# Four tiny reads of the late input tensors, issued by ScalarE first

### What does this kernel compute?

```python
def reference(x, WQ, WK, WV, WO, gamma, beta, router_w, router_bias, up, gate, down, sh_gate, sh_up, sh_down):
    h = layernorm(x)
    Q, K, V = rotate(h @ WQ), rotate(h @ WK), h @ WV
    R = ((Q @ K.T) * decay_mask) @ V                      # per head, causal
    x = x + layernorm(group_norm(R, gamma, beta) @ WO)
    h = layernorm(x)
    combine = scatter(softmax(top_2(h @ router_w.T + router_bias)))
    hidden = silu(h @ gate) * (h @ up)                    # 16 experts, 64 wide
    y = sum_over_experts(combine * (hidden @ down)) + (silu(h @ sh_gate.T) * (h @ sh_up.T)) @ sh_down.T
    return x + layernorm(y)
```

### Which lines change?

ScalarE issues four transfers before its table load. Each reads 16 rows (every eighth row) of one late tensor, 4 numbers (16 bytes) of each row, into a tile of its own, `early`, that nothing reads. One semaphore counts them, and SyncE waits for it at the very end, after the stores.

```diff
@@ STAGES
     act="""
-        sqrt_table.0 take_w.0 take_w.1 take_v.0.0 x_eps.0 take_v_ps x_shift.0 take_v.0.1 x_spread_act.1 take_v.1.0
+        touch sqrt_table.0 take_w.0 take_w.1 take_v.0.0 x_eps.0 take_v_ps x_shift.0 take_v.0.1 x_spread_act.1 take_v.1.0
@@ build
         scrap = sb("scrap", [P, 3])
+        early = sb("early", [P // 8, 4 * 4])
...
-                "high_act", "high_dve")
+                "high_act", "high_dve", "touched")
@@ def _(sp)
             sp.wait_ge(sems["stored"], upto("stored", B - 1))
+            sp.wait_ge(sems["touched"], 4 * 16)
@@ def _(act)
+            def touch():
+
+                for i, src in enumerate((third_in, gates, ups, downs)):
+                    rows = src.rearrange("(a eighth) c -> a eighth c", eighth=8)
+                    act.dma_start(early[:, i * 4:i * 4 + 4], rows[:, i, 0:4]).then_inc(sems["touched"], 16)
```

More of the change, by code:

```diff
@@ L756, in silu @@
                 activate(sil[n][:, :], bank_gate[(b * UNITS + n) % 2][:, 0:N], ACT.Silu).then_inc(sems["sil_done"], 1)
-            run(dict(sqrt_table=sqrt_table, silu_table=silu_table, take_w=take_w, take_qt=take_qt, take_inter=take_inter, take_k=take_k, take_v=take_v,
+            run(dict(touch=touch, sqrt_table=sqrt_table, silu_table=silu_table, take_w=take_w, take_qt=take_qt, take_inter=take_inter, take_k=take_k, take_v=take_v,
                      x_shift=x_shift, x_spread_act=x_spread_act, x_eps=x_eps,
```

### What did one profiled run look like?

The page is one execution under the profiler, slowest core; times in us unless marked ns, Lnnn a source line. Parts: engine busy times, 40 slices in busy tenths (PEclk is TensorE's granted clock), DMA queues, the critical chain, the costliest instruction groups (busy, mean ns, idle before and its releaser), DMA issues.

```text
span 56.2 us, 1151 instructions; the slowest of 8 cores (55.5 to 56.2 us)
## 1 busy us (share of the span) xinstructions
PE 48.1 (86%) x318; PEld 40.8 (73%) x318; DVE 37.4 (67%) x129; ACT 32.5 (58%) x104; POOL 37.5 (67%) x64
## 2 busy tenths in 40 slices
PE   1999999999879965759999999999999999999000
PEld 1997978563633640739799998999999999999000
DVE  0355979999999999996844982493203368637920
ACT  4601074069746569826998967857588446691200
POOL 5874729949999996097029699746997779590000
PEclk9999999999999999999999999999999999999985
DMA  0499799970000000000000000000000000000211
GB/s 0 154 251 96 189 285 309 305 269 13 0 0 0 17 0 0 0 0 6 0 0 0 0 0 0 6 12 0 0 0 0 0 0 0 0 0 0 96 36 61
DMA packets 1158, 2.96 MB, mean 53 GB/s; under 512 B 128, under 2 KB 384, under 8 KB 1152
## 3 DMA queue, kind: packets, MB, share of 16 engines
q1 hardware_dynamic: 1152, 2.89, 18.3%
HBM read 2.63 MB, written 0.26 MB: 51 GB/s over the span
## 4 chain that ended last, share of the span: by engine, by line
PE 65%; DVE 22%; issue 5%; DVEq 1%; POOL 1%; ACT 1%; ACTq 0%; POOLq 0%
PE state L594 7%; PE state L418 7%; DVE ret_sb L874 4%; PE state L583 4%; DVE qs L860 4%; PE state L526 4%; PE state L527 4%; PE state L528 4%; PE bank_v L594 4%; PE bank_k L448 3%; PE bank_q L526 2%; PE bank_q L448 2%; PE state L469 2%; DVE bank_v L874 2%; PE bank_k L526 2%
## 5 line engine op out<-in xcount | busy, mean ns | idle before, releaser
L750 ACT ACTIVATE cbc<-state 128x256 f32<-128x256 f32 x16 | 6.1, 383 | 4.5 <-PE state L583 4.4
L770 POOL TENSOR_TENSOR kv<-qk,v 128x512 f32<-128x512 f32 x7 | 7.3, 1067 | 1.5 <-ACT v L649 1.4
L469 PE MATMUL state<-kv,upto_now 128*128 128x512 f32 x16 | 7.9, 601 | 0.3 <-POOL kv L770 0.3
L1127 POOL TENSOR_TENSOR part<-sil,cbc 128x256 f32<-128x256 f32 x8 | 5.9, 737 | 1.8 <-ACT cbc L750 1.8
L1127 POOL TENSOR_TENSOR hid<-part,cbc 128x256 f32<-128x256 f32 x8 | 5.7, 732 | 0.4 <-ACT cbc L750 0.2
L594 PE MATMUL state<-w_down,hid 128*128 128x128 f32 x36 | 5.9, 275 | 0.0
L526 PE MATMUL state<-xm_hi,w_up 128*128 128x256 f32 x18 | 5.7, 315 | 0.0
L968 DVE TENSOR_TENSOR hid<-state,part 128x256 f32<-128x256 f32 x8 | 3.4, 422 | 3.4 <-POOL part L1127 1.5
L860 DVE TENSOR_TENSOR qs<-state,qk 128x512 f32<-128x512 f32 x8 | 5.4, 674 | 0.0
L583 PE MATMUL state<-comb_t,sel 128*128 128x256 f32 x16 | 5.3, 332 | 0.0
L418 PE MATMUL state<-zeros 128*128 128x128 f32 x18 | 4.1, 398 | 1.2 <-POOL zeros L1006 1.2
(11 more groups left out here) (191 smaller groups left out, 148.1 us busy)
## 6 DMA issues: line engine op xcount, KB each, us to landing
g_in<-in_gates SPq DMA_DIRECT2D x1, 584.0 KB, 8.0
u_in<-in_ups SPq DMA_DIRECT2D x1, 576.0 KB, 9.4
w_down<-in_downs SPq DMA_DIRECT2D x1, 576.0 KB, 10.3
third<-in_third SPq DMA_DIRECT2D x1, 320.0 KB, 6.5
second<-in_second SPq DMA_DIRECT2D x1, 257.0 KB, 3.6
first<-in_first SPq DMA_DIRECT2D x1, 256.0 KB, 2.7
result<-x SPq DMA_DIRECT2D x2, 128.0 KB, 2.2
```

Of the source, the lines that this page charges most:

```text
L469: mm(state[r][:, half(h)], upto_now[:, :], kv[b][r][h][:, :], start=True, stop=True).then_inc(sems["pre_ps"], 1)
L770: return engine.tensor_tensor(kv[b][r][h][:, :].rearrange("p (h v u) -> p h v u", v=DH, u=DH), k.unsqueeze(2).broadcast_to([P, HH, DH, DH] ...
L1127: tt(dst[:, :], other[:, :], cbc[n - 1][:, :], ALU.mult).then_inc(weight_used(b, n)[0], 1)
```

### How fast was the old version?

| | us |
|---|---|
| median of 3 runs (57.86 to 58.82) | 57.92 |
| the profiled execution, its own time | 58.1 |
| its span on the slowest core (55.5 to 56.2 over the cores) | 56.2 |
| TensorE busy | 48.1 |
| VectorE busy | 37.4 |
| GpSimd busy | 37.5 |
| ScalarE busy | 32.5 |

### Did it help?

The kernel now needs 1.1% less time.

The changed kernel takes 57.22 us (median of 7 runs, 57.14 to 58.19) against 57.87 us before in the same comparison (57.77 to 58.82); the ratio is 0.9894, 95% interval 0.9867 to 0.9922. That is 0.65 us less. Core 0 had the same mean clock in both profiles, 0.998.

What follows compares the result with a forecast made beforehand. The prediction took the arrival of `third` to bound the first 9 us. 57.92 us less 0.5 us for its earlier landing, with the added issues costing nothing, gave 57.4 us, range 56.9 to 58.2 us.

Steps and rivals of the forecast that it cites:

- What bounds the kernel at its start: First 9 us: arrival of `third` bounds; VectorE and TensorE go on at 8.38 and 8.40 us after 0.95 and 0.78 us idle.
- The dip in the transfer rate: While late tensors load: slices of 308, 137, 186, 310 GB/s; two low ones lose 416 KB, about 1.3 us.
- the first access to the late tensors: At the loads: may cause part of the dip; tiny reads ahead recover half, landing `third` 0.65 us earlier.
- The 0.5 us of the sum: Start of kernel: gain taken from `third` landing 0.65 us earlier, at most 0.8 us usable, GpSimd's outer products holding some.
- The cost on ScalarE: ScalarE's start: four issues, about 0.42 us each, 1.7 us in all; table load ends near 3.8 us, costing nothing.
- The other side: First loads: dip has another cause; tiny transfers delay `first`, `second`, `third` by half a microsecond, passed on in full, 58.4 us.

### Why was the prediction right in its number and wrong in its reason?

**The measured outcome and its main cause.** The kernel became 0.65 us faster, 57.22 us against 57.87 us. The cores' spans became shorter because four more instructions at the start of ScalarE's program took away a pause of 0.31 us ahead of its last two square roots of the heads. With the four transfers kept and ScalarE's instructions back in their old places, by leaving out four waits that repeat earlier ones, the pause was back (0.37 us from a wait instruction to the square root behind it instead of 0.06 us), the mean span of the eight cores was 55.70 us as before (55.71 us), and the ratio was 1.0032 (0.9981 to 1.0083). With four tiny activations in place of the transfers, the pause was gone and the mean span was 55.35 us, against 55.37 us for the changed kernel.

**How 0.31 us becomes the result.** With both kernels on one chip the mean span of the cores was 55.37 us instead of 55.71 us, 0.34 us less; the pause accounts for 0.31 us of it. The time of the kernel is that of its slowest core, and there the longest span fell by 0.43 us on the mean, from 56.09 to 55.66 us; what it fell beyond the 0.34 us is within the scatter. Above that, the part of the time that lies outside the longest span was 1.78 us (1.72 us in the first measurement) against 1.91 us. This second part is measured, but its cause is open, and the 0.65 us are not fully accounted for.

With the pause gone and no transfers, the time outside was 2.27 us with one added activation and 2.58 us with four, and the ratios were 1.0014 and 0.9996; with the transfers and the old places it was 1.89 us. That reads as if the new places alone gave their gain back outside the spans, but it is not shown. Over every execution, times of 2.4 us or more outside the spans came in 15 of 54 of the kernel before, nearly all of them left out of these means, in 13 of 24 with activations, mostly kept, and in none of 53 with transfers. Whether the activations add such executions, whether the transfers prevent them, and what they are is open: no run moved ScalarE's instructions by wait instructions alone, without a transfer or an activation.

**What bounds the kernel at its start.** The prediction said that `third` is waited for, with 0.95 and 0.78 us of idle time ahead of it on VectorE and TensorE. The trace of core 0 showed that and it stands for that execution. As a place for a gain it was overrated: on the changed kernel's core 0 `third` landed 1.1 us sooner after its issue and TensorE began on it 0.03 us sooner, as `second` had landed later, 4.0 instead of 3.0 us after its issue, and TensorE then waited for VectorE. How early each load lands on a core differs from run to run by more than the change could bring.

**The dip in the transfer rate.** This step failed. The prediction took half of a dip worth 1.3 us for the first access to the late tensors. Four transfers that touched only `first` and `second` gave a mean span of 55.23 us, as short as with `third` alone touched (55.36 us) or the other three alone (55.36 us); the kernel before has 55.74 us. The dip was shallow, 217 and 221 GB/s, in an execution with no tiny transfer, and deep, 137 and 186, in the one that the prediction read. `third` landed on the mean of the cores at 7.39 to 7.71 us in the three kernels without tiny transfers and at 7.17 to 7.69 us in the eight executions with them. One profiled execution was taken for a fixed property of the kernel. The Trainium skill, page "DMA: Bandwidth & Descriptors", section "Issuing engines are not separate DMA queues", says that transfers started by different engines run on the same 16 DMA engines and interleave; the runs here agree in so far as a second issuing engine brought no measurable gain (ratio 1.0032).

**The 0.5 us of the sum.** It was near the measured 0.65 us by accident. The term that it was meant for, the tensor `third` landing earlier, is with the transfers alone not distinguishable from zero (ratio 1.0032). What the runs showed in its place, the pause of 0.31 us and 0.1 to 0.2 us outside the spans, was not in the sum.

**The cost on ScalarE.** This held: the four issues took 0.41 to 0.44 us each, the table load ran from 2.66 to 3.94 us, and the first real activation still had to wait 0.58 us for TensorE. What was missed is that an added instruction can have an effect by the place that it takes, too, here more than 20 us later. The other side, transfers that hold up the loads and give 58.4 us, did not show.

**What the pause is** stays open. It goes with the places in ScalarE's program and not with data or a moment: it came between 24.6 and 26.0 us on the different cores, always ahead of record 59 (counted from 0) where that is the square root behind its wait. With every instruction one place further, record 59 is the wait instruction, where ScalarE idles anyway. With four places, as in the changed kernel, it is another activation, and that begins 0.03 us behind the end of the one before it: so place 59 by itself brings no pause that is seen, and a delay there may be hidden behind the work that still runs.

A late fetch of instructions is the main suspect. Every core of all eleven profiled executions has one transfer of 8 KB of instructions between 22 and 27 us. In the two kernels with the pause it begins 0.64 to 0.95 us after the delayed square root, and in the nine executions without the pause 1.5 to 1.9 us before that square root. It moves with the pause, but as it begins after it, it is not what was waited for, and the trace does not tell which engine it is for. No transfer of instructions begins within the pause on any core. The Trainium skill, page "Runtime: NRT & Kernel Launch", section "Instruction fetch mechanics", says that each engine's instructions are fetched in blocks of 16 KiB (256 instructions), by a DMA queue that works ahead, and that the cost of crossing such a border is mostly hidden. The traces here have packets of 8 KB as well as of 16 KB, and ScalarE's program has 145 records in them; if the pause is such a crossing, which is not shown, 0.31 us of it was not hidden.

### What carries over to other kernels?

When a small change at the start of a program pays, compare the two traces stage by stage over the whole span before the change's purpose is believed: here the distance between two stages 25 us later had changed, by 0.31 us, on every core alike. Keep one part of a change and compensate the other, in both directions; adding an idle instruction, or leaving out waits that repeat earlier ones, shifts an engine's instructions without touching its work. Look at several executions before a dip in the transfer rate is read as a cost, as it can be another one in the next run. And look at the time outside the spans in every execution before a ratio of 1.00 is read as no gain.

### What did the runs show of the hardware that was not expected?

- A square root of ScalarE was 0.31 us late (0.37 us from the wait instruction ahead of it instead of 0.06 us), on all eight cores, in both kernels that had it as record 59 of ScalarE's program, and in none of the nine executions that had it as record 60, 62 or 63. One 8 KB transfer of instructions moved with it, from 0.64 to 0.95 us behind the square root to 1.5 to 1.9 us ahead of it.
- The profile puts such a pause down to the producer: "0.84 <-DVE gn_v" held 0.31 us that were ScalarE's own: the wait instruction for VectorE's sums stood 0.02 us behind them.
- ScalarE's queue issued four transfers from 1.15 to 2.99 us, the first two begun while its table load ran from 0.80 to 2.08 us, though they stood behind it in the program.
- The part of the time outside the cores' spans is not a constant: 1.89 us on the mean before, 1.7 to 1.8 us with transfers and the new places. Values of 2.4 us or more came in 15 of 54 executions of the kernel before and in 13 of 24 with added activations, and in none of 53 with a transfer issued by ScalarE. What sets it is open.
